# Three of four stages of a transformer layer written out row by row in place of two-row hardware loops

## The edit

The loops of prepare, mix and experts are replaced by Python loops that write every row into the instruction streams of all five engines. Row numbers are then constants, so each semaphore target and each DRAM address is a constant too. The order of the instructions within a row, the buffers, the waits and the arithmetic stay as they are.

```diff
             row(0, 0, 0)
             row(1, 1, 0)
             row(2, 0, 1)
-            with engine.Fori(0, (B - 6) // 2) as i:
-                row(i * 2 + 3, 1, i + 1)
-                row(i * 2 + 4, 0, i + 2)
-            for b in range(B - 3, B):
+            for b in range(3, B):
                 row(b, b % 2, b // 2)
...
             row(-1, 1, "lead")
             row(0, 0, "first")
-            with engine.Fori(0, B // 2 - 1) as i:
-                row(i * 2 + 1, 1, "")
-                row(i * 2 + 2, 0, "")
+            for b in range(1, B - 1):
+                row(b, b % 2, "")
             row(B - 1, 1, "last")
             row(B, 0, "tail")
...
             row(-1, 1, "lead")
             row(0, 0, "first")
-            with engine.Fori(0, B // 2 - 1) as i:
-                row(i * 2 + 1, 1, "")
-                row(i * 2 + 2, 0, "")
+            for b in range(1, B - 1):
+                row(b, b % 2, "")
             row(B - 1, 1, "last")
```

## What the kernel has to compute

```python
xn = _layernorm(x)
return x + _L0_attn_ref(xn, ...) + _L0_ffn_ref(xn, ...)

# _L0_attn_ref: 16 heads of 8, with relative keys and values (clipped at 20)
attn = softmax((q @ k.T + q . rel_k[idx]) / sqrt(8))
out = (attn @ v + attn . rel_v[idx]) @ Wo.T + bo

# _L0_ffn_ref: attention with 4 heads over one shared compressed key and value,
# then a top-2 mixture of 8 SwiGLU experts and one shared expert
nx = _rmsnorm(X, g1)
X = X + softmax(Q @ Kc.T * scale) @ Vc @ Wo.T
nx = _rmsnorm(X, g2)
rw = softmax(nx @ Wr.T + expert_bias); topw, topi = top_k(rw, 2); topw = softmax(topw)
combine = sum(one_hot(topi) * topw)
moe = swiglu_shared(nx) + sum_e combine[:, e] * swiglu_e(nx)
return X + moe
```

## The kernel as it stood

| what | value |
|---|---|
| time, median of 3 runs | 2548.1 us (2545.23 to 2548.66) |
| the profiled execution's own time | 2547.91 us |
| its span in the profile | 2546.1 us |
| TensorE matmul busy | 2275.5 us (89%) |
| VectorE busy | 1902.7 us (75%) |
| ScalarE busy | 1585.2 us (62%) |
| GpSimd busy | 1037.4 us (41%) |
| instructions | 96676 |
| instruction fetch, the two queues | 4.34 MB and 0.79 MB |

### One profiled run, no edit

One profiled execution on the slowest core, in us unless ns is written; L12 is line 12 of the kernel. 1 busy time (PEld: TensorE's weight loads), 2 busy tenths in 40 slices (PEclk: granted clock), 3 DMA queues, 4 the chain that ended last, 5 costly groups with the idle time before them and its releaser, 6 DMA issues. The chain is left out here.

```text
span 2546.1 us, 96676 instructions
## 1 busy us (share of the span) xinstructions
PE 2275.5 (89%) x37544; PEld 1602.9 (63%) x37544; DVE 1902.7 (75%) x3734; ACT 1585.2 (62%) x3954; POOL 1037.4 (41%) x1350
## 2 busy tenths in 40 slices
PE   5763499999999999999999999879999996999999
PEld 3442377777777767776777777646656664666665
DVE  5664488888888878887888888647776764787777
ACT  3442377777778878887878778647767762222222
POOL 5665345555554555455545554300000002333332
PEclk8887699999999999999999999979999997999999
DMA  6887245555555554554554544300101001111010
GB/s 193 269 259 224 80 107 118 112 116 115 124 112 116 118 120 111 116 116 113 110 119 114 122 110 100 59 26 26 37 25 37 25 30 63 29 29 33 25 37 17
DMA packets 568111, 242.65 MB, mean 95 GB/s; under 512 B 462278, under 2 KB 531526, under 8 KB 563142
## 3 DMA queue, kind: packets, MB, share of 16 engines
q1 hardware_dynamic: 567750, 237.52, 37.3%
HBM read 134.13 MB, written 103.29 MB: 93 GB/s over the span
## 5 line engine op out<-in xcount | busy, mean ns | idle before, releaser
L884 ACT ACTIVATE a_probs<-a_bank_s,a_neg_max 128x512 f32<-128x512 f32 x1024 | 693.7, 683 | 182.0 <-DVE a_neg_max L819 179.9
L819 DVE TENSOR_REDUCE a_neg_max<-a_bank_s 128x2 f32<-128x1024 f32 x512 | 627.0, 1225 | 55.5 <-DVE a_bank_s L798 3.2
L671 PE MATMUL a_bank_pt<-a_ident,a_probs 128*128 128x128 f32 x4096 | 568.4, 281 | 6.2 <-issue 4.3
L671 PEld LDWEIGHTS a_bank_pt<-a_ident,a_probs 128*128 128x128 f32 x4096 | 442.6, 142 | 110.6 <-issue 62.3
L864 ACT ACTIVATE a_probs_t<-a_bank_pt 128x512 f32<-128x512 f32 x512 | 305.6, 597 | 168.3 <-PE a_bank_pt L671 158.9
L805 DVE COPY a_probs_t<-a_bank_pt 128x512 f32<-128x512 f32 x512 | 349.9, 683 | 28.9 <-PE a_bank_pt L671 24.1
L660 PE MATMUL a_bank_s<-a_k,a_q 48*32 48x512 bf16 (+15 forms) x4096 | 271.1, 286 | 71.3 <-DMA a_kl<-scr_parts 66.6
L697 PE MATMUL a_bank_o<-a_probs_t,a_v 128*32 128x32 f32 (+2 forms) x15872 | 304.5, 226 | 5.0 <-issue 4.8
L697 PEld LDWEIGHTS a_bank_o<-a_probs_t,a_v 128*32 128x32 f32 x15872 | 243.4, 111 | 61.6 <-ACT a_probs_t L864 40.2
L660 PE MATMUL a_bank_s<-a_kl,a_q 48*32 48x204 bf16 (+14 forms) x3840 | 241.9, 265 | 23.8 <-ACT a_probs L884 18.3
L1543 ACT ACTIVATE e_gate<-e_bank_g 128x512 f32<-128x512 f32 x144 | 86.0, 597 | 275.7 <-PE e_bank_g L1482 275.7
(11 more groups left out here) (161 smaller groups left out, 3594.0 us busy)
## 6 DMA issues: line engine op xcount, KB each, us to landing
scr_probs<-a_probs SPq DMA_DIRECT2D x256, 144.0 KB, 5.6
a_raw<-scr_qr SPq DMA_DIRECT2D x256, 96.0 KB
scr_qr<-p_qr SPq DMA_DIRECT2D x64, 320.0 KB, 2.5
a_feat<-scr_probs SPq DMA_DIRECT2D x256, 78.0 KB
scr_parts<-p_sp SPq DMA_DIRECT2D x144, 128.0 KB, 2.8
a_left<-scr_probs SPq DMA_DIRECT2D x256, 64.0 KB, 2.5
a_q<-scr_parts SPq DMA_DIRECT2D x32, 192.0 KB
a_k<-scr_parts SPq DMA_DIRECT2D x32, 192.0 KB
```

Source lines behind the costliest of these rows:

```text
L671: ins = nc.tensor.transpose(b_pt[bank_of(job)][:, 0, t * P:(t + 1) * P], probs[(u - 1) % 4][:, j, MAX_REL + t * P:MAX_REL + (t + 1) * P], ...
L819: nc.vector.tensor_reduce(neg_max[:, 2 * pair:2 * pair + 2], b_s[:, 2 * pair:2 * pair + 2, :], AX.X, ALU.max, negate=True).then_inc(max_ok, 1)
L884: nc.scalar.activation(probs[u % 4][:, j, MAX_REL:MAX_REL + S], b_s[:, j, :], ACT.Exp, bias=neg_max[:, j:j + 1], accum_out=sums[:, t, j, u ...
```

## On the chip

The edit hardly moved the run time (-0.28%).

| | before | after |
|---|---|---|
| median of 20 runs each | 2546.84 us (2536.26 to 2561.51) | 2541.36 us (2531.64 to 2547.26) |
| ratio | | 0.9972, 95% interval 0.9961 to 0.9983 |
| the profiled execution, its span | 2547.91 us, 2546.1 us | 2545.12 us, 2543.3 us |
| instructions | 96676 | 93488 |
| instruction fetch, the two queues | 4.34 and 0.79 MB | 4.98 and 1.00 MB |

The kernel became 0.28% faster: 0.0028 x 2546.84 = 7.1 us, between 4.3 and 9.9 us by the interval. The two medians lie 5.5 us apart. The profiled execution of after is one of its slower ones, so the two spans differ by only 2.8 us: experts took 5.9 us less (422.0 us from its first routing exponential to the end of the span, against 427.8), but attend began 2.5 us later and the start of mix took some 3 us longer. What the change did is therefore read stage by stage.

A forecast was written before the change was run, and what follows sets the result against it. Experts was taken as bound by TensorE with VectorE close behind, mix by TensorE, prepare by DMA queues. 2548.1 - 2.9 (experts) - 0.5 (mix) - 0 (prepare) = 2544.7 us, between 2538 and 2551 us 8 times in 10.

The forecast's parts named there:

- the likeliest case: Whole kernel: a time within 0.2% of before, chance 0.55; faster by over 0.2% had 0.35, slower by over 0.2% 0.10.
- the term for experts: Experts: seven turns of the loop at 0.42 us, 2.9 us saved; register arithmetic within a row costs nothing.
- the seven waits of VectorE: Experts: VectorE waits for nothing visible before its product, 3.1 us in all, at most 0.5 each, showing the turns.
- its reason: Mix: TensorE is busy 334.3 of 336.0 us, so turns are hidden; at most 1.7 us available, 0.5 us counted.
- The reason: Prepare: bound by DMA queues, busy 0.86 of the time at 264 GB/s in the loop, so 0 us saved.
- The forecast's way to a slower kernel: Prepare: slower written-out rows cost 3.7 us, fetches some 5 us, ending at 2553.4 us; slower by over 0.2% had 0.10.
- Code fetch: The stages' code: a few thousand more instructions to fetch; attend, already written out, shows such streams can feed TensorE.
- the forecast's slower case: Prepare: code fetches queue behind its saturated DMA, some 5 us more, within the way to 2553.4 us.

## Review

### Why the forecast of 2544.7 us was near, and too small a gain

The forecast was a gain of 3.4 us (0.13%), most likely within 0.2% of before. Measured is a gain of 7.1 us (0.28%), with an interval from 4.3 to 9.9 us. The direction was right and the time lies in the range of 2538 to 2551 us. But a change within 0.2% was called the likeliest case and the measured ratio lies beyond it, and the gain was sized at about half.

**The main cause.** In experts, the last of the four stages, VectorE's own stream became shorter at the end of each row (one of the 16 batch entries), where TensorE waits for it. With VectorE alone written out in experts, and all other engines still in their loops, a row took 25.58 us, as in the full change; with all engines but VectorE written out it stayed at 25.84 and 26.25 us, as before. With experts alone written out the kernel ran at 0.9977 of the time before, 5.9 us less, and the stage, from its first routing exponential to the end, took 421.5 us instead of 427.8. What is left of the 7.1 us lies inside the interval.

**The step that failed.** The forecast gave experts 2.9 us, seven turns of the loop at 0.42 us, and put the register arithmetic within a row at nothing, since nothing pointed to it. It compared rows with a turn (26.25 us) with rows without one (25.83 us), but both hold register work, and written out both take 25.58 us. So the term for experts was 2.9 us and measured 6.3 us in the stage. Of that, 14 rows x 0.25 = 3.5 us is the register work that was left out. With a loop of six rows, no row inside the body was under 25.83 us though none was near a turn, which parts this cost from the turn's. The turn itself was priced rightly at 0.42 us, but counted once too often: a body that runs seven times jumps back six times, 2.5 us. The remaining 0.3 us holds the entry to the loop. Of the seven waits of VectorE that the forecast read as turns, six are turns (0.5 us each) and the first is the entry to the loop:

```profile
2156.30 0.69 DVE L1652 TENSOR_TENSOR e_hid<-e_gate,e_bank_u 128x512 f32<-128x512 f32 x1 [0.20 <-issue]
```

**Why it hits there.** At the end of a row VectorE runs the routing chain, small operations of 0.15 to 0.19 us, between the products of gate and up projection that TensorE's down projection reads. Ahead of such a product the loop's code has instructions that work out what it must wait for. The time from the start of the routing's last sum to the start of the next product was 0.27 us in the body, 0.67 us at a turn and is 0.10 us now. Two products earlier, behind a comparison of the same chain, it was 0.19 us and is 0.11 us. The two together, 0.17 + 0.08 us, are the 0.25 us of a row. Elsewhere in the row VectorE waits for the gates of ScalarE (0.65 to 1.54 us at a time), and the register work is hidden behind that wait.

The trace has records of the register instructions, though the views count them as no engine's work. Inside the body two of them, of 46 and 40 ns, stand between the last sum and the product, with a semaphore wait of 21 ns between them; written out there is one semaphore wait. At a turn the count of the loop register and the branch come on top, and behind the branch VectorE issued nothing for 0.24 us. Those on the line of the loop, before (ns least/median/most):

```profile
L1429 DVEq FUSED_REGOPS  x7: 85/85/93, 2156.0 to 2468.8; - x7
L1429 DVEq ALU_OP  x7: 40/40/40, 2208.0 to 2520.5; - x7
L1429 DVEq COMPARE_BRANCH  x7: 50/56/74, 2208.1 to 2520.6; - x7
```

**Mix** was forecast to give 0.5 us, since TensorE is busy 334.3 of 336 us. Its rows fell from 26.00 to 25.98 us, 0.3 us in all, as its reason has it. The kernel with mix alone written out came out at 1.0012 of the time before (interval 1.0001 to 1.0023), which the rows don't explain and which is left open.

**Prepare** was forecast to give nothing, as bound by DMA queues that are busy 0.86 of the time. The effect was that: with prepare alone written out the ratio was 0.9986, interval 0.9967 to 1.0004. The reason was not: in the kernel before, a row of 11.07 us (88.02 to 99.09 us) ran at a granted clock of 1.00 and a DMA share of 0.82, and the row ahead of it, of 13.69 us, at 0.75 and 0.84. What parts them is TensorE's clock, not the queues. The forecast's way to a slower kernel had slower written-out rows in it, and these came: they settle at 13.65 us, where the loop's rows took 11.07 to 14.09 us and 13.07 on average, and the last norm came 5.9 us later (211.25 us against 205.31). The granted clock of TensorE from 39 to 187 us was 0.76 instead of 0.82. There, and with prepare alone written out too, it falls in every row from the fifth on to the lower of its two levels, 1.2 GHz, behind a wait of 3.4 us for VectorE, and the first eight matmuls of the relative scores then take 4.47 us, where the next eight, at the full level, take 2.32. Before, behind waits of 3.5 us, it fell in some rows and not in others, and two rows in which it didn't took 11.07 us. The start of attend isn't set by that pace: its first matmul waits for loads of what prepare stored. TensorE ended prepare 6.6 us later (229.24 us against 222.63), and the gap in front of attend's first matmul, 60.5 us before, became 4.1 us shorter. So in the profiled execution of after it came 2.5 us later (285.66 us against 283.15), and with prepare alone written out 1.2 us earlier; in five kernels with prepare's loop unchanged it came between 282.8 and 285.0 us.

**Code fetch** grew by 0.64 + 0.21 = 0.85 MB. It was forecast to be harmless, and in mix and experts it was nearly so: TensorE stayed as full in mix, and the rows of experts got shorter. The 5 us that the forecast's slower case added for fetches behind prepare's DMA did not show either, with prepare alone written out at 0.9986 of the time before. One row of experts took 25.94 us instead of 25.58; whether a fetch held VectorE there is not shown.

### What to carry to other kernels

In experts the hardware loop cost time on one engine, and only where its next instruction was wanted at once: one stream out of five gave the whole gain of the stage (25.58 us a row with VectorE alone written out), and it can be written out alone. To price it, don't compare rows with and without a turn, because both hold the register work of the waits; compare the gap between two neighbouring instructions of that engine with the same gap in rows whose targets are constants. Count the jumps back, one less than the times that the body runs. A longer body isn't a safe middle way: with six rows in the body instead of two the one turn cost 3.38 us, so look at the gap behind the turn first.

### What the runs showed of the hardware

A turn of the loop in experts left VectorE idle for 0.48 us with a body of two rows (251 instruction records on that engine, 66 of them register work), and for 3.21 us with a body of six rows (747 records, 190 of them register work). Behind the branch itself VectorE issued nothing for 0.24 and 2.94 us. With six rows, two packets of instruction fetch moved in that time, the first 0.09 us behind the branch's start; with two rows, none moved from 2207 to 2510 us, in which all six jumps back lie. The Trainium skill, in Runtime: NRT & Kernel Launch, section Instruction fetch mechanics, says that most engines hold 512 instructions and that a taken branch to a place outside what is held waits for a DMA fetch. By that rule the two-row body is held and the six-row body isn't, and the trace agrees: 0.24 against 2.94 us, without and with a fetch.

The same two-row loop of experts had dearer turns in the kernel with prepare alone written out, though its code was not changed: 0.80 us from the last sum to the product instead of 0.67 us, and rows of 26.37 us instead of 26.25. Why is not shown.

TensorE's clock in prepare came out differently for the same matmuls: at the full level in some rows of the loop, and at the lower one in every row from the fifth on where prepare was written out, 2.32 against 4.47 us for eight of them. It goes beyond the profiled executions: the mean granted clock of a whole execution was 0.948 to 0.955 in the 20 of after and 0.948 to 0.957 in the 10 with prepare alone written out, against 0.954 to 0.962 in 42 of the kernel before. At the start of mix, in instructions that are the same, the second norm came 16.48 us behind the first before, at a granted clock of 0.71, and 19.53 us after, at 0.50. With prepare alone written out it was 19.51 us at 0.50, and in five kernels with prepare's loop unchanged it was 16.5 to 18.1 us. Whether prepare has a part in that is not shown: each is one execution.
